# A graph layer on one core: hT by a transposing DMA per x tile in place of TensorE transposes

## The edit

h is no longer transposed on TensorE. ScalarE writes the high half and VectorE the low half of h in the natural layout into hn, a double buffer that shares its memory with kn, and SyncE issues one transposing DMA per x tile, which writes both halves of all four feature chunks of hT (128 x 1024 f16). The h pieces leave the PSUM ring. The first z piece of a batch, and the first copy into kn, wait for the landing of the last transposes; the high half of tile k waits until the transpose of tile k-2 has landed.

```diff
+        hn = kn[:, :, :, :, :].rearrange("p c n q j -> p (c n q j)").rearrange("p (i f) -> p i f", i=2)
...
-            seq = order(last) + ([] if last else [("z", k) for k in range(ZT)])
+            seq = [piece for piece in order(last) if piece[0] != "h"] + ([] if last else [("z", k) for k in range(ZT)])
...
+            def transpose_h(b, i):
+
+                sp.wait_ge(lo_ready["h"], nth(T, b, i))
+                sp.sem_inc(hT_begun, 1)
+                sp.dma_start_transpose(hT[:, :, :, i * P:(i + 1) * P].rearrange("p a c n -> p (a c) n"),
+                                       hn[:, i % 2, :]).then_inc(hT_landed[i % 2], 16)
...
+            for i in range(T):
+                transpose_h(0, i)
...
             def batch(b, last):
                 if not last:
+                    sp.wait_ge(full["diag"], nth(DG, b, 0))
+                    for i in range(XL):
+                        load_xl(b + 1, i)
+                    sp.wait_ge(full["v"], nth(T, b, T - 1))
                     for i in range(T):
-                        if i < XL:
-
-                            sp.wait_ge(full["diag"], nth(DG, b, 0))
-                        else:
-
-                            sp.wait_ge(full["h"], nth(T, b + 1, i - XL))
-                        load_xl(b + 1, i)
-
-                    sp.wait_ge(full["h"], nth(T, b + 1, T - 1))
+                        transpose_h(b + 1, i)
+                        if i + XL < T:
+
+                            load_xl(b + 1, i + XL)
...
+            def high_h(i, t, ready, free=None):
+
+                if free is not None:
+                    act.wait_ge(hT_landed[i % 2], free)
+                act.wait_ge(h_ready, ready)
+                nc.scalar.activation(hn_part(i, HI), t, ACT.Copy).then_inc(hi_ready["h"], 1)
...
                     if kind == "h":
-                        high("h", b + 1, k, where["h", k][0])
+                        high_h(k, xl[:, k % XL, :], nth(T, b + 1, k), landed(b + 1, k) - 16)
...
-            def high_row(b, i):
+            def high_row(b, last, i):
                 act.wait_ge(k_ready, nth(T, b, i))
+                if i == 0:
+
+                    for k in range(2):
+                        act.wait_ge(hT_landed[k], landed(b if last else b + 1, T - 1))
...
+            def low_h(b, i, t):
+
+                dve.wait_ge(hi_ready["h"], nth(T, b, i))
+                nc.vector.tensor_tensor(hn_part(i, LO), t, hn_part(i, HI), ALU.subtract).then_inc(lo_ready["h"], 1)
...
-            def h_piece(b, k, where, src):
-                pe.wait_ge(h_ready, nth(T, b, k))
-                for c in range(KC):
-                    last = transpose(where[:, c * P:(c + 1) * P], src[:, c * P:(c + 1) * P])
-                last.then_inc(full["h"], 1)
+            def hT_of(b, i):
+
+                for k in (i - 1, i):
+                    pe.wait_ge(hT_landed[k % 2], landed(b, k))
...
                         if k == 0:
-                            pe.wait_ge(lo_ready["h"], nth(T, b + 1, T - 1))
+                            hT_of(b + 1, T - 1)
```

More of the change, by code:

```diff
@@ L123, in gnn_kernel @@
     assert HALF == 2 and ZT == 2 * T and T % HB == 0 and RAW1_AT < OFF
-    assert (len(order(False)) + ZT) % PM == 0 and (T + ZT) % PM == 0
+    assert (len(order(False)) - T + ZT) % PM == 0 and ZT % PM == 0
     with ExitStack() as ctx:
@@ L210, in gnn_kernel @@
         stats_ready, ln_ready, h_ready = sem("stats_ready"), sem("ln_ready"), sem("h_ready")
-        full = {k: sem(f"{k}_full") for k in ("diag", "v", "row", "off", "h", "z")}
+        full = {k: sem(f"{k}_full") for k in ("diag", "v", "row", "off", "z")}
+        hT_landed, hT_begun = [sem(f"hT_landed{i}") for i in range(2)], sem("hT_begun")
         hi_ready = {k: sem(f"{k}_hi") for k in ("v", "h", "z")}
@@ L223, in gnn_kernel @@
         pool_step, vec_step = sem("pool_step"), sem("vec_step")
-        COUNT = {"diag": DG, "v": T, "row": RW, "off": OFF, "h": T, "z": ZT}
+        COUNT = {"diag": DG, "v": T, "row": RW, "off": OFF, "z": ZT}
         FREED = {"diag": diag_copied, "v": lo_ready["v"], "row": row_copied, "off": off_done,
-                 "h": lo_ready["h"], "z": lo_ready["z"]}
+                 "z": lo_ready["z"]}
         def nth(per_batch, b, i):
@@ L233, in batch_of, with landed @@
         def batch_of(kind, b):
-            return b + 1 if kind in ("h", "z") else b
+            return b + 1 if kind == "z" else b
+        def landed(b, i):
+            return 16 * nth(T // 2, b, i // 2)
         def ring(last):
-            seq = order(last) + ([] if last else [("z", k) for k in range(ZT)])
+            seq = [piece for piece in order(last) if piece[0] != "h"] + ([] if last else [("z", k) for k in range(ZT)])
             where = {}
@@ L250, in gnn_kernel @@
                 [("h", k) for k in range(T // 2, T)] + [("z", k) for k in range(KC, ZT)]
-        FIRST = {p: (ring_bank[g % PM], first[g - PM] + (-1,) if g >= PM else None) for g, p in enumerate(first)}
+        first_z = [piece for piece in first if piece[0] == "z"]
+        FIRST = {p: (ring_bank[g % PM], first_z[g - PM] + (-1,) if g >= PM else None) for g, p in enumerate(first_z)}
         RAW4 = min(q for q, piece in enumerate(raw_pieces) if piece[1] == 4)
@@ L289, in split_target, with hn_part @@
                 return v[:, p, k, :]
-            if kind == "h":
-                return hT[:, p, :, k * P:(k + 1) * P]
             m, e, hf = z_tile(k)
             return zT[m][:, p, e, hf * BANK:(hf + 1) * BANK]
-        def split_source(kind, bank_):
-            return bank_[:, :].rearrange("p (k n) -> p k n", k=KC) if kind == "h" else bank_[:, :]
+        def hn_part(i, p):
+            return hn[:, i % 2, p * D:(p + 1) * D]
         block = ctx.enter_context(nc.Block())
@@ L459, in high @@
                 act.wait_ge(full[kind], nth(COUNT[kind], b, k))
-                nc.scalar.activation(split_target(kind, k, HI), split_source(kind, where), ACT.Copy).then_inc(hi_ready[kind], 1)
+                nc.scalar.activation(split_target(kind, k, HI), where[:, :], ACT.Copy).then_inc(hi_ready[kind], 1)
             def make_h(b, i, t):
@@ L483, in _ @@
                     high_weights(0)
-                high(kind, 0, k, FIRST[kind, k][0])
+                if kind == "z":
+                    high(kind, 0, k, FIRST[kind, k][0])
+                else:
+                    high_h(k, x0[:, k, :], nth(T, 0, k), landed(0, k - 2) if k > 1 else None)
                 if kind == "h" and k + 2 < T:
@@ L517, in batch @@
                             exp_row(b, T - 1)
-                            high_row(b, 1)
+                            high_row(b, last, 1)
                         high("v", b, k, where["v", k][0])
@@ L537, in batch @@
                     if kind == "off" and last and k == SPLIT0_AT:
-                        high_row(b, 0)
+                        high_row(b, last, 0)
                 if not last:
@@ L544, in batch @@
                     if s < T and not last:
-                        high_row(b, s)
+                        high_row(b, last, s)
                         high("z", b + 1, 2 * s, where["z", 2 * s][0])
                     if 0 < s < T - 1 and last:
-                        high_row(b, s + 1)
+                        high_row(b, last, s + 1)
                     for k in z_behind(s):
@@ L594, in low @@
                 dve.wait_ge(hi_ready[kind], nth(COUNT[kind], b, k))
-                nc.vector.tensor_tensor(split_target(kind, k, LO), split_source(kind, where), split_target(kind, k, HI),
+                nc.vector.tensor_tensor(split_target(kind, k, LO), where[:, :], split_target(kind, k, HI),
                                         ALU.subtract).then_inc(lo_ready[kind], 1)
+            def low_h(b, i, t):
+                dve.wait_ge(hi_ready["h"], nth(T, b, i))
+                nc.vector.tensor_tensor(hn_part(i, LO), t, hn_part(i, HI), ALU.subtract).then_inc(lo_ready["h"], 1)
             def statistics(i, b=None):
@@ L641, in _ @@
                     split_weights(0)
-                low(kind, 0, k, FIRST[kind, k][0])
+                if kind == "z":
+                    low(kind, 0, k, FIRST[kind, k][0])
+                else:
+                    low_h(0, k, x0[:, k, :])
                 if kind == "h" and k + 4 < T:
@@ L777, in batch @@
                     if kind == "h":
-                        low("h", b + 1, k, where["h", k][0])
+                        low_h(b + 1, k, xl[:, k % XL, :])
                         if k + 2 < T:
@@ L880, in _ @@
                     transpose_weights(2)
[L881 to L886, removed]
+                if kind == "z":
+                    where, before = FIRST[kind, k]
+                    if before:
+                        free_of(before, 0)
                     if k % KC == 0:
-                        pe.wait_ge(lo_ready["h"], T // 2 if k == 0 else T)
+                        hT_of(0, T // 2 - 1 if k == 0 else T - 1)
                     z_piece(0, k, where)
@@ L929, in batch @@
```

(4 more changed lines are left out.)

## The computation

```python
def reference(x, adj, W_lang, W_grav, W_V, W_O, gate_logit, log_sigma):
    h = relu(layernorm(x))
    z_l, z_g, v = h @ W_lang.T, h @ W_grav.T, h @ W_V.T
    zn = z_l / max(norm(z_l), 1e-8)
    A_l = max(zn @ zn.T, 0) * (1 - eye)
    d2 = max(sq + sq.T - 2 * z_g @ z_g.T, 0)       # sq: squared norms of the rows of z_g
    A_g = exp(-d2 / (2 * exp(log_sigma)**2)) * (1 - eye)
    K_l, K_g = (A * adj / max(sum(A * adj, -1), 1e-8) for A in (A_l, A_g))
    K = sigmoid(gate_logit) * K_l + (1 - sigmoid(gate_logit)) * K_g
    return x + (K @ v) @ W_O.T
```

## The kernel as it stood

| | |
|---|---|
| time, median of 3 runs | 1429.66 us (1428.34 to 1429.88) |
| span of the profiled execution | 1426.0 us |
| TensorE (PE) busy | 1337.1 us, 94% |
| VectorE (DVE) busy | 915.8 us, 64% |
| ScalarE (ACT) busy | 430.3 us, 30% |
| chain that ended last | PE 60%, DVE 25%, issue 9%, ACT 3%, DMA 1% |
| idle of PE before the aggregation (L976) | 31.4 us, 26.3 of it ended by the DMA that writes KT |
| wait of ACT for the h transposes (L824) | 42.3 us, 23 times |

### One profiled run, no edit

How to read it: one execution, slowest core, us unless ns; L and a number is a source line. 1 busy time by engine, 2 the same in 40 slices (tenths; PEclk the granted TensorE clock), 3 DMA queues, 4 the chain that set the end, 5 groups by cost and what they waited for, 6 DMA issues and landing times.

```text
span 1426.0 us, 22899 instructions
## 1 busy us (share of the span) xinstructions
PE 1337.1 (94%) x8216; PEld 806.7 (57%) x8216; DVE 915.8 (64%) x2192; ACT 430.3 (30%) x703; POOL 131.2 (9%) x356
## 2 busy tenths in 40 slices
PE   2999989999999999999999999999999999999977
PEld 2564656655556555656556465565555655566544
DVE  4334987359853688438883498735985368834893
ACT  2323422134222432134321342213422243212320
POOL 3201200021001200013000120002100120000000
PEclk7999999999999999999999999999999999999989
DMA  8000034310442113411344003431044111440135
GB/s 309 1 31 15 17 133 145 109 31 30 141 152 64 31 60 133 154 40 31 100 137 149 15 22 130 145 105 31 31 140 155 61 31 60 141 147 8 60 103 177
DMA packets 77222, 127.46 MB, mean 89 GB/s; under 512 B 8496, under 2 KB 41264, under 8 KB 77104
## 3 DMA queue, kind: packets, MB, share of 16 engines
q1 hardware_dynamic: 77104, 125.86, 26.8%
HBM read 75.50 MB, written 50.33 MB: 88 GB/s over the span
## 4 chain that ended last, share of the span: by engine, by line
PE 60%; DVE 25%; issue 9%; ACT 3%; DMA 1%; SPq 0%; DVEq 0%; POOL 0%
PE bank L837 41%; PE bank L976 16%; DVE mask_l L697 4%; DVE tri L744 4%; PE bank L824 3%; DVE mask_g L683 2%; DVE kn L706 2%; DVE zT L595 2%; ACT mask_l L563 2%; DVE mask_l L683 2%; DVE mask_l L678 1%; DVE mask_g L678 1%; DVE stats L604 1%; PE bank L895 1%; DVE xr L810 1%
## 5 line engine op out<-in xcount | busy, mean ns | idle before, releaser
L837 PE MATMUL bank<-zT 128*128 128x128 f16 (+3 forms) x3456 | 392.9, 272 | 5.3 <-issue 4.8
L976 PE MATMUL bank<-v,KT 128*128 128x512 f16 x1536 | 352.1, 387 | 31.4 <-DMA KT<-k_squares 26.3
L837 PE MATMUL bank<-hT,W 128*128 128x512 f16 x1536 | 350.9, 380 | 4.3 <-DVE hT L595 4.3
L837 PEld LDWEIGHTS bank<-zT 128*128 128x128 f16 x3456 | 258.6, 98 | 125.8 <-issue 8.4
L976 PEld LDWEIGHTS bank<-v,KT 128*128 128x128 f16 x1536 | 220.4, 145 | 149.0 <-issue 21.3
L837 PEld LDWEIGHTS bank<-hT,W 128*128 128x128 f16 x1536 | 150.2, 98 | 171.6 <-issue 6.9
L837 PE MATMUL bank<-W,hT 128*128 128x512 f16 x768 | 168.0, 379 | 0.0
L460 ACT ACTIVATE zT<-bank 128x512 f16<-128x512 f32 x128 | 75.3, 594 | 279.8 <-PE bank L837 279.7
L563 ACT ACTIVATE mask_l<-mask_l,wr 128x1024 f32<-128x1024 f32 x64 | 73.4, 1147 | 220.2 <-DVE wr L692 220.2
L595 DVE TENSOR_TENSOR zT<-bank,zT 128x512 f16<-128x512 f32 x128 | 87.5, 684 | 78.2 <-ACT zT L460 78.2
L701 DVE STREAM_TRANSPOSE mask_g<-mask_l 128x1024 f32<-128x1024 f32 x64 | 131.1, 2049 | 2.2
(11 more groups left out here) (96 smaller groups left out, 877.6 us busy)
## 6 DMA issues: line engine op xcount, KB each, us to landing
k_squares<-kn SPq DMA_DIRECT2D x64, 512.0 KB, 2.6
KT<-k_squares SPq DMA_DIRECT2D x256, 128.0 KB, 2.8
xr<-in_x_dram SPq DMA_DIRECT2D x64, 256.0 KB, 3.1
out_dram<-xr SPq DMA_DIRECT2D x64, 256.0 KB, 2.8
KT<-in_x_dram SPq DMA_DIRECT2D x56, 256.0 KB, 2.9
adjm<-in_adj_dram SPq DMA_DIRECT2D x1, 4096.0 KB, 22.2
v<-in_x_dram SPq DMA_DIRECT2D x4, 512.0 KB, 8.4
tri<-in_L_gnn_W_lang_dram SPq DMA_DIRECT2D x1, 1024.0 KB, 5.9
```

Source lines behind the costliest of these rows:

```text
L837: last = nc.tensor.matmul(dst, lhs(pl), rhs(pr), start=at == 0, stop=at == n - 1)
L976: last = nc.tensor.matmul(product_bank(i, last_batch)[:, :], KT[:, i % 2, :, pl, j], v[:, pr, j, :], start=at == 0, stop=at == T * len(PAS ...
```

## Expected

TensorE was taken to bound the kernel nearly everywhere, with VectorE as full where the change acts. Some 16 us in seven loop batches plus twice 4 us in the first made +24 us: 1454 us, range 1426 to 1510.

## Timing with the edit

Slower: a run takes 1.9% more time than it did.

The changed kernel takes 1456.16 us (median of 4 runs, 1455.63 to 1457.15) against 1429.0 us for the kernel before in the same session: the ratio is 1.0194, with a 95% interval of 1.0179 to 1.0208. It is slower by 27 us. The span of its profiled execution is 1454.3 us, 28.3 us more than before.

A forecast was written before the change was run, and what follows sets the result against it.

The forecast's parts named there:

- the 3.5 us per batch: TensorE without h's four f32 transposes per x tile: 8 tiles free 3.5 us per batch, 25 us over seven in-loop batches.
- the 2 us put on it: Part of TensorE's freed time that full VectorE passes on: 2 us per batch, from VectorE's idle gaps before 150 us.
- The landing of the transpose: Before the first z matmul: the 256 KB transposing DMA, estimated at 6 us, starts z about 3.5 to 4.5 us later.
- The case named for a faster kernel: Transpose lands in about 3 us, z only about 1 us later, slack covers it: about 1422 us; faster given 0.15.
- The first copy into kn waits for the landing: First kn copy, at 173.24 us before the change, also waits since kn and hn share memory; no separate size given.
- The net per loop batch: Seven loop batches: later z start, partly absorbed by slack, nets about +2 to +2.5 us each, some 16 us.
- the slack of 2.34 us: At the aggregation at 184.72 us: 2.34 us of slack behind its DMA absorbs part of z's later start.
- The first batch was put at twice 4 us: First batch, whose z products wait for landings too: a loss of twice 4 us.
- The sum: Whole kernel: some 16 us in seven loop batches and twice 4 us in the first batch, +24 us.
- The slow case that the prediction named: A landing of 10 us would throttle the double-buffered hn and add 70 us or more; no separate chance given.

## Review

### Why the prediction came out as it did

The prediction said 1454 us; the kernel took 1456.2 us, 27 us more than before. The way and the size are right, but the size partly by luck: two terms of the sum were off by 4 and by 8 us in opposite directions. The main cause is that the transposed h now comes with the latency of a DMA at places where TensorE, which uses it, has nothing else to do. Of the 28.3 us between the two spans about 16.4 are lost once, in the first batch, and 12.1 in the seven loop batches.

In the loop TensorE stands idle for 4.46 us per batch for the last landing, and its clock then falls to half. The kernel without any transpose, in which nothing waits for a landing, takes 1423.7 us, and its seven batches are 19.1 us shorter than with the change. The 12.1 us are these 19.1 less the 7.0 us that the engine time freed on TensorE gave back. In the first batch TensorE waits 30.0 and 10.3 us for landings; with the first batch alone put back to TensorE's transposes the kernel takes 1438.6 us, 17.5 us less.

Times within a batch are counted below from ScalarE's copy of colT, an instruction that occurs once per batch.

- **TensorE and VectorE are both full where h is made, so only a part of the 3.5 us per batch counts.** This was right in kind; the 2 us put on it were too much for this order. With no transposes at all and nothing to wait for, a batch gained 1.0 us (7.0 us in seven), as TensorE then waited 20.2 us in all for VectorE to empty the PSUM ring. With the eight h tiles made earlier among the off pieces and nothing else changed, these waits are 1.8 us, the waits for the landing in the loop are gone, and the kernel takes 1417.9 us: 38 us less than with the late places, and 4.0 us less per batch than before the change. What freed engine time is worth was set by the order around it.
- **The landing of the transpose was put at 6 us, as its scattered two-byte writes should need more than a plain load.** This step failed: it is 3.0 us (median of 64), the same as the 3.1 us of a plain load of 256 KB. The case named for a faster kernel was just this, a landing of about 3 us and 1422 us in all, and it did not hold either: the first z piece starts 46.4 us after the colT copy against 44.4 us before, so z starts 2.0 us later, not 1, because the last half of h was begun hardly sooner (42.3 us after that copy, against 42.9 us). VectorE was expected 2 us earlier there and came 0.6 us earlier: it waits for ScalarE, which waits for VectorE's own off pieces.
- **What the prediction left out: the clock.** After 4.46 us of idle time the granted clock is 0.50 and the next twelve matmuls take 5.30 instead of 2.75 us. With matmuls that keep TensorE busy in that time the clock stays at 1.00 and the seven batches are 7.1 us shorter (1184.9 to 1177.8), although the filling itself delayed the z piece. The Trainium skill, in "TensorE: Matmul & The Clock Gate", section "HAM oscillation — how this bites in real kernels", describes a kernel in which a wait for DMA makes the next matmuls run at the lower clock; the trace agrees, with 0.50 after the idle time.
- **The first copy into kn waits for the landing, which adds to the loss.** This did not cost anything: the copy starts 46.3 us after the colT copy, against 46.8 us before.
- **The net per loop batch, +2 to +2.5 us, some 16 us in seven.** Measured: +12.1 us, 1.7 per batch. It came out near by errors that cancel: a landing that was taken too long by 3 us and a copy into kn that was not held up, against VectorE's smaller gain and a fall of the clock that was not counted. The trace adds up otherwise: z starts 2.0 us later and its first piece takes 2.55 us longer, the slack of 2.34 us in front of the aggregation covers a part, and the aggregation starts 2.2 us later (60.5 against 58.3 us). By this count the slack would have covered the late start alone.
- **The first batch was put at twice 4 us.** This term was too small by half: it is 16.4 us. The first transpose took 15.3 us to land, behind the 4 MB load of adj; with that load and two of 256 KB issued after the transposes the longest landing was 5.1 us, the first batch 5.3 us shorter and the kernel 4.7 us faster. The other 11 us are in the trace, but no run parts them: a landing of some 3.4 us stands before each of the two sets of z products, ScalarE waits 3.0 and 0.6 us in the second half for a transpose to free a half of the double buffer, and the second set takes 12.08 us instead of 10.52 after its idle time. With no DMA transposes 3.3 us are lost there all the same: TensorE stands idle for 5.5 us before the second set, which then takes 12.6 us.
- **The sum.** +24 us was forecast; the spans of the two profiled executions differ by 28.3 us and the medians by 27 us. The first batch was put 8 us too low and the loop 4 us too high.

One rival was tested and fell: that the earlier places of the h tiles are a gain of their own. The kernel before with the same earlier places took 1429.9 us, 0.14% more than in its own order. The slow case that the prediction named, a landing of 10 us, did not occur.

The Trainium skill, in "DMA: Bandwidth & Descriptors", section "Rules for kernel authors", advises to issue a DMA early and to wait for its semaphore late, so that its fixed cost overlaps with work. These runs agree: with the last transpose issued some 3 us before its use the kernel was 27 us slower than before, and with the same transposes, of 3.0 us each, but the last low half of h ready 7 us before its use, it was 10 us faster. Of the 40.0 us that this move took off the seven batches, no more than about half is the wait with its clock: the kernel with no transposes in the late places got 19.1 us, and the other 20.9 us go with TensorE's shorter waits for VectorE.

### What to carry to other kernels

When work moves from an engine to a DMA, the order that was right for the engine need not be right for the DMA: move the producer earlier by at least one landing time before judging the change. Here that one edit turned 27 us lost into 10 us gained, about half of it by the landing and half by VectorE's order. Price an idle time of TensorE like the 4.46 us here with the slower matmuls behind it (2.55 us), and look at the start of the kernel by itself, where in this kernel the queues were full and nothing hid a landing.

### What the runs showed of the hardware

- A DMA transpose of 128 x 1024 f16 within SBUF landed in 3.0 us, as fast as a plain 256 KB load, though it moved its bytes in far smaller packets (those under 512 B rose from 8496 to 76080 with 64 transposes). Its issue held the SyncE queue for 1.2 us, against 0.44 us for a plain load:

```profile
152.61 1.23 SPq L320 DMA_TRANSPOSE hT<-kn  x1
...
154.03 0.44 SPq L311 DMA_DIRECT2D KT<-in_x_dram  x1
```

- Behind a 4 MB load and two of 256 KB the same transpose took 15.3 us; with these loads issued after the transposes the longest landing was 5.1 us.
- TensorE's clock was at 0.50 after 4.46 us without work, and the twelve matmuls behind it took 5.30 us instead of 2.75.
